# Last feed-forward of a hybrid block: a chunk over four rounds, with the norm on ScalarE and two low halves on GpSimd

**Profile.** The page is one execution under the profiler, slowest core; times in us unless marked ns, Lnnn a source line. Parts: engine busy times, 40 slices in busy tenths (PEclk is TensorE's granted clock), DMA queues, the critical chain, the costliest instruction groups (busy, mean ns, idle before and its releaser), DMA issues. The chain is left out here.

```text
span 6306.6 us, 148338 instructions
## 1 busy us (share of the span) xinstructions
PE 5711.6 (91%) x58240; PEld 3139.5 (50%) x58240; DVE 4653.1 (74%) x7917; ACT 4259.2 (68%) x7858; POOL 4189.3 (66%) x4596
## 2 busy tenths in 40 slices
PE   5888888886999999999999999999999999999677
PEld 3444444442555555555555555555555555554445
DVE  6888888885767766676767677667777677775999
ACT  4545455552777777777777777777777777776454
POOL 3444444444888888888888888888888888885111
PEclk9888898986999999999999999999999999999888
DMA  1221222225777777777777777777777777774332
GB/s 54 64 82 62 82 63 81 72 69 157 216 221 220 217 223 221 219 222 222 221 218 220 223 220 220 221 222 220 219 220 221 220 220 222 222 217 148 123 111 87
DMA packets 835630, 1101.26 MB, mean 175 GB/s; under 512 B 69937, under 2 KB 780661, under 8 KB 834933
## 3 DMA queue, kind: packets, MB, share of 16 engines
q1 hardware_dynamic: 834932, 1091.77, 56.8%
HBM read 568.20 MB, written 523.23 MB: 173 GB/s over the span
## 5 line engine op out<-in xcount | busy, mean ns | idle before, releaser
L1075 DVE TENSOR_REDUCE at_mx_sb<-at_mx 128x1 f32<-128x512 f32 x4096 | 2634.0, 685 | 1153.1 <-PE at_mx L1151 1152.9
L997 ACT ACTIVATE at_p<-at_st 128x512 f32<-128x512 f32 x4096 | 2226.2, 596 | 425.7 <-PE at_st L1121 395.3
L972 POOL TENSOR_TENSOR at_pos<-at_win,at_one 128x384 f16<-128x384 f32 x2048 | 1697.3, 829 | 626.3 <-DMA at_win<-scr_tab 623.4
L974 POOL TENSOR_TENSOR at_pos<-at_win,at_pos 128x384 f16<-128x384 f32 x2048 | 1882.4, 919 | 160.7
L991 ACT ACTIVATE at_tab<-at_tab_bank 128x384 f32<-128x384 f32 x2048 | 1008.8, 493 | 628.8 <-PE at_tab_bank L1163 599.4
L1185 PE MATMUL at_o<-at_p,at_v 128*32 128x256 f32 x16384 | 1309.0, 391 | 0.2
L1138 PE MATMUL at_mx<-at_k,at_q 55*128 55x128 f16 (+3 forms) x6912 | 1029.2, 292 | 2.1 <-DVE at_mx_sb L1075 0.9
L1110 PE MATMUL at_st<-at_q,at_k 55*128 55x512 f16 (+3 forms) x6912 | 1017.4, 295 | 0.8 <-ACT at_p L997 0.2
L1121 PE MATMUL at_st<-at_ident_h,at_pos 128*128 128x128 f16 x11264 | 967.0, 219 | 0.0
L1121 PEld LDWEIGHTS at_st<-at_ident_h,at_pos 128*128 128x128 f16 x11264 | 737.2, 98 | 75.1 <-issue 57.2
L1163 PE MATMUL at_tab_bank<-at_wt,at_q 51*128 51x384 f16 x2048 | 675.9, 330 | 92.8 <-DMA at_q<-scr_far 29.8
(11 more groups left out here) (185 smaller groups left out, 6415.5 us busy)
## 6 DMA issues: line engine op xcount, KB each, us to landing
scr_tab<-at_tab SPq DMA_DIRECT2D x1024, 384.0 KB, 3.5
at_win<-scr_tab SPq DMA_DIRECT2D x1024, 384.0 KB, 4.2
at_k<-scr_k SPq DMA_DIRECT2D x768, 64.0 KB, 2.9
scr_v<-pj_vp SPq DMA_DIRECT2D x32, 1024.0 KB, 5.3
at_v<-scr_v SPq DMA_DIRECT2D x128, 256.0 KB, 3.1
pj_xl<-in_x SPq DMA_DIRECT2D x32, 512.0 KB, 6.2
scr_x<-pj_xb SPq DMA_DIRECT2D x32, 512.0 KB, 3.0
at_q<-scr_q SPq DMA_DIRECT2D x256, 64.0 KB
```

The source lines that it names most:

```text
L972: pool.tensor_tensor(part[:, 0:TW], src[:], one[:].to_broadcast([P, TW]), ALU.mult).then_inc(tab_hi, 1)
L974: pool.tensor_tensor(part[:, LO:WW], src[:], part[:, 0:TW], ALU.subtract).then_inc(tab_lo, 1)
L997: act.activation(pt[s % PTS][:, hh * CH:(hh + 1) * CH], st[unit(n, s, hh) % RING][:], ACT.Exp)\
L1075: dve.tensor_reduce(mx[i // NT][:, kh, hh * NT + i % NT:hh * NT + i % NT + 1], mx_bank[unit(p, w, hh) % RING][:], AX_X, ALU.max, negate=True)\
```

**Starting point.**

| | before |
|---|---|
| median of 3 runs | 6303.85 us (6295.54 to 6304.75) |
| profiled execution, its own time | 6308.36 us |
| its span | 6306.6 us |
| busy over the whole span: PE, DVE, ACT, POOL | 91%, 74%, 68%, 66% |
| end of the span's 40 slices, PE | ...9999677 |
| the same, DVE | ...7775999 |
| the same, POOL | ...8885111 |
| the same, granted TensorE clock | ...9999888 |

**Reference program.**

```python
def _layernorm(x, axis=-1, eps=1e-05):
    m = jnp.mean(x, axis=axis, keepdims=True)
    v = jnp.var(x, axis=axis, keepdims=True)
    return (x - m) / jnp.sqrt(v + eps)

# the feed-forward (B, T, C = 16, 1024, 256)
x_prev = jnp.concatenate([jnp.zeros((B, 1, C), x.dtype), x[:, :-1, :]], axis=1)
xr = mu_r * x + (1.0 - mu_r) * x_prev
xk = mu_k * x + (1.0 - mu_k) * x_prev
r = jax.nn.sigmoid(jnp.einsum('btc,dc->btd', xr, W_r))
k = jnp.einsum('btc,dc->btd', xk, W_k)
k_act = jnp.square(jax.nn.relu(k))
out = r * jnp.einsum('btc,dc->btd', k_act, W_v)

# the layers
x = x + recurrence(_layernorm(x))
x = x + ffn(_layernorm(x))
x = x + attention(_layernorm(x))
x = x + ffn(_layernorm(x))
```

**Change tried.** In `finish` a chunk now goes through four rounds: in round r the sum, statistics and norm of chunk r, the mix and high halves of chunk r-1, the k and r products and the low half of ka of chunk r-2, and the v product, gate and output of chunk r-3. There are 35 rounds for 32 chunks. ScalarE applies the norm as `rstd*x + shift`, with the shift (-mean*rstd) made by a small VectorE instruction; there is one buffer for the normalized chunk instead of two. GpSimd makes the low halves of xk and xr. The sum has six buffers instead of four, and one semaphore counts the stores. In the shared helpers the mix now waits for the earlier low halves before xk too, and the gate is a method of its own, which `project` calls just ahead of the output.

```diff
--- before.py
+++ after.py
@@ -53,6 +53,7 @@
 HALF = S // 2
 PTS = 4
 TGS = 4
+FXB = 6
 
 
 R_ONE = 3 * HD
@@ -133,13 +134,16 @@
 class Norm:
 
 
-    def __init__(self, m, tag, low=False):
+    def __init__(self, m, tag, low=False, on_act=False):
         self.stats = [m.sb(f"{tag}_stats{c}", [P, NT, 6]) for c in range(2)]
         self.mv = [m.sb(f"{tag}_mv{c}", [P, NT, 2]) for c in range(2)]
         self.ve = [m.sb(f"{tag}_ve{c}", [P, NT]) for c in range(2)]
         self.rstd = [m.sb(f"{tag}_rstd{c}", [P, NT]) for c in range(2)]
         self.gap = m.sb(f"{tag}_gap", [P, 1])
-        self.xn = [m.sb(f"{tag}_xn{c}", [P, NT, D]) for c in range(2)]
+        self.xn = [m.sb(f"{tag}_xn{c}", [P, NT, D]) for c in range(1 if on_act else 2)]
+        if on_act:
+            self.shift = [m.sb(f"{tag}_shift{c}", [P, NT]) for c in range(2)]
+            self.shift_done, = m.sems(f"{tag}_shift_done")
 
         self.stats_done, self.rstd_done, self.norm_done, self.tr_ready, self.tr_copied = m.sems(" ".join(
             f"{tag}_{n}" for n in "stats_done rstd_done norm_done tr_ready tr_copied".split()))
@@ -162,6 +166,19 @@
         pool.wait_ge(self.rstd_done, u * 2 + 1)
         pool.tensor_tensor(self.rstd[c][:], self.ve[c][:], minus_half[:], ALU.pow).then_inc(self.rstd_done, 1)
 
+    def dve_shift(self, dve, u, c):
+
+        dve.wait_ge(self.rstd_done, u * 2 + 2)
+        dve.scalar_tensor_tensor(self.shift[c][:], self.mv[c][:, :, 0], -1.0, self.rstd[c][:], ALU.mult, ALU.mult)\
+           .then_inc(self.shift_done, 1)
+
+    def act_apply(self, act, u, c, src):
+
+        act.wait_ge(self.shift_done, u + 1)
+        for t in range(NT):
+            act.activation(self.xn[0][:, t, :], src[:, t, :], ACT.Identity, bias=self.shift[c][:, t:t + 1],
+                           scale=self.rstd[c][:, t:t + 1]).then_inc(self.norm_done, 1)
+
     def dve_apply(self, dve, u, c, src):
 
         dve.wait_ge(self.rstd_done, u * 2 + 2)
@@ -175,7 +192,7 @@
         for f in range(NF):
             free(f)
             for t in range(NT):
-                tr = pe.transpose(banks[f][:, t * P:(t + 1) * P], self.xn[c][:, t, f * P:(f + 1) * P], ident[:])
+                tr = pe.transpose(banks[f][:, t * P:(t + 1) * P], self.xn[c % len(self.xn)][:, t, f * P:(f + 1) * P], ident[:])
             tr.then_inc(self.tr_ready, 1)
 
     def act_copy(self, act, u, c, banks, dst):
@@ -194,10 +211,10 @@
 class Ffn:
 
 
-    def __init__(self, m, tag, tr_banks, banks, v_banks, w):
+    def __init__(self, m, tag, tr_banks, banks, v_banks, w, on_act=False):
 
         self.w, self.tr_banks, self.banks, self.v_banks = w, tr_banks, banks, v_banks
-        self.ln = Norm(m, tag)
+        self.ln = Norm(m, tag, on_act=on_act)
 
         self.xt = [m.sb(f"{tag}_xt{c}", [P, NF, CH + 1]) for c in range(2)]
         self.diff = m.sb(f"{tag}_diff", [P, NF, CH])
@@ -237,8 +254,7 @@
            .then_inc(self.diff_done, 1)
         dve.wait_ge(self.diff_done, u + 1)
         for dst, mu in ((self.xk, self.w["mu_k"]), (self.xr, self.w["mu_r"])):
-            if dst is self.xr:
-                wait_pos(dve, self.lo_done, u * 2)
+            wait_pos(dve, self.lo_done, u * 2)
             for f in range(NF):
                 dve.scalar_tensor_tensor(dst[:, f, :], self.diff[:, f, :], mu[:, f:f + 1],
                                          self.xt[c][:, f, 0:CH], ALU.mult, ALU.add).then_inc(self.mixed, 1)
@@ -304,7 +320,7 @@
 
         token_major(pe, self.v_banks, self.w["wv"], self.ka2, self.v_ready, free, *self.waits(pe, u, 2))
 
-    def dve_out(self, dve, u, x):
+    def dve_gate(self, dve, u):
 
         for h in range(2):
             dve.wait_ge(self.r_done, u * 2 + h + 1)
@@ -312,6 +328,8 @@
             dve.scalar_tensor_tensor(self.rv[:, 2 * h:2 * h + 2, :], self.tr[:, 2 * h:2 * h + 2, :], 1.0,
                                      self.v_banks[h][:].rearrange("p (t d) -> p t d", t=2),
                                      ALU.add, ALU.mult).then_inc(self.rv_done, 1)
+    def dve_out(self, dve, u, x):
+
         dve.wait_ge(self.rv_done, u * 2 + 2)
         dve.scalar_tensor_tensor(x[:], self.rv[:], 0.5, x[:], ALU.mult, ALU.add).then_inc(self.x_done, 1)
         dve.wait_ge(self.x_done, u + 1)
@@ -653,6 +671,7 @@
                 if on[2]:
                     split(u - 2, kh, kl, kh_done, kl_done, v["bk"], k_stored, bank[4:6])
                 if on[1]:
+                    ffn.dve_gate(dve, u - 1)
                     ffn.dve_out(dve, u - 1, xb[1 - c])
                 if nxt >= 1:
                     ln1.dve_low(dve, u + 1, bank[2:4], lnt)
@@ -1255,24 +1274,24 @@
         minus_half = m.sb("fi_minus_half", [P, NT])
         xl = [m.sb(f"fi_xl{c}", [P, NT, D]) for c in range(2)]
         at = [m.sb(f"fi_at{c}", [P, NPR, NT, HP * HD]) for c in range(2)]
-        xb = [m.sb(f"fi_xb{i}", [P, NT, D]) for i in range(4)]
-        ffn = Ffn(m, "f2", bank[6:8], bank[0:4], bank[4:6], {"wr": w["ffn_wr"], "wk": w["ffn_wk"], "wv": w["ffn_wv"], **v})
+        xb = [m.sb(f"fi_xb{i}", [P, NT, D]) for i in range(FXB)]
+        ffn = Ffn(m, "f2", bank[6:8], bank[0:4], bank[4:6], {"wr": w["ffn_wr"], "wk": w["ffn_wk"], "wv": w["ffn_wv"], **v},
+                  on_act=True)
         w_loaded, consts_set, x3_done = m.sems("f2_w_loaded f2_consts_set x3_done")
         w_copied, w_split = m.sems("f2_w_copied f2_w_split")
         x_loaded = m.sems("x2_loaded0 x2_loaded1")
-        out_stored = m.sems(" ".join(f"out_stored{i}" for i in range(4)))
+        out_stored, = m.sems("out_stored")
         loads = [(w32[n], rows(a[n])) for n in w_names] + [(v[n], a[n]) for n in v] + [(ident, a["ident"])]
         w_all = 16 * len(loads)
         nu = nb * NC
 
+        LAST = 3
+
         def rounds(eng, body):
 
 
-            def at(u):
-                body(u, u // 2, u % 2, u % 4, lambda d: (u + d) // 4, nu - 1 - u)
-
-            for u in range(nu):
-                at(u)
+            for r in range(nu + LAST):
+                body(r, lambda lag: 0 <= r - lag < nu)
 
         block = ctx.enter_context(nc.Block())
 
@@ -1292,35 +1311,34 @@
 
             load_x(0, 0)
             load_x(0, 1)
-            for u in range(2, 4):
-                sp.wait_ge(x3_done, u - 1)
-                load_x(1, u - 2)
-
-            def body(u, b, c, s, gen, nxt):
-                if nxt >= 4:
-
-                    sp.wait_ge(x3_done, u + 3)
-                    load_x(b + 2, c)
-                sp.wait_ge(ffn.x_done, u + 1)
-                sp.dma_start(a["out"][b, c * CH:(c + 1) * CH, :].rearrange("(t p) d -> p t d", p=P), xb[s][:])\
-                  .then_inc(out_stored[s], 16)
+
+            def body(r, on):
+                if on(-2):
+                    sp.wait_ge(x3_done, r + 1)
+                    load_x(r // 2 + 1, r % 2)
+                if on(3):
+                    u = r - 3
+                    sp.wait_ge(ffn.x_done, u + 1)
+                    wait_pos(sp, out_stored, u * 16)
+                    sp.dma_start(a["out"][u // 2, u % 2 * CH:u % 2 * CH + CH, :].rearrange("(t p) d -> p t d", p=P), xb[u % FXB][:])\
+                      .then_inc(out_stored, 16)
 
             rounds(sp, body)
-
-            for sem in out_stored:
-                sp.wait_ge(sem, 16 * (nu // 4))
+            sp.wait_ge(out_stored, 16 * nu)
 
         @block.gpsimd
         def _(pool):
             pool.memset(minus_half[:], -0.5).then_inc(consts_set, 1)
             pool.memset(eps[:], EPS).then_inc(consts_set, 1)
             pool.wait_ge(consts_set, 2)
-            ffn.ln.pool_rstd(pool, 0, 0, eps, minus_half)
-            ffn.ln.pool_rstd(pool, 1, 1, eps, minus_half)
-
-            def body(u, b, c, s, gen, nxt):
-                if nxt >= 2:
-                    ffn.ln.pool_rstd(pool, u + 2, c, eps, minus_half)
+
+            def body(r, on):
+                if on(2):
+                    ffn.low(pool, r - 2, 1)
+                if on(0):
+                    ffn.ln.pool_rstd(pool, r, r % 2, eps, minus_half)
+                if on(1):
+                    ffn.low(pool, r - 1, 0)
 
             rounds(pool, body)
 
@@ -1329,21 +1347,25 @@
             act.wait_ge(w_loaded, w_all)
             split_weights(act, None, w32, w, w_copied, w_split, None, act)
 
-            ffn.act_input(act, 0, 0)
-            ffn.act_high(act, 0, 0)
-            ffn.act_high(act, 0, 1)
-
-            def body(u, b, c, s, gen, nxt):
-                ffn.act_k(act, u)
-                ffn.act_square(act, u)
-                if nxt >= 1:
-                    ffn.act_input(act, u + 1, 1 - c)
-                ffn.act_high(act, u, 2)
-                wait_pos(act, ffn.rv_done, u * 2)
-                ffn.act_r(act, u)
-                if nxt >= 1:
-                    ffn.act_high(act, u + 1, 0)
-                    ffn.act_high(act, u + 1, 1)
+            def body(r, on):
+                if on(1):
+                    ffn.act_input(act, r - 1, (r - 1) % 2)
+                if on(3):
```

(87 more changed lines are left out.)

**Estimate beforehand.** VectorE was taken to bound the last feed-forward: 10.5 us of work plus 2.2 us lost beside GpSimd made 12.7 us a chunk, 45 us saved, some 6 us given back: 6304 - 39 = 6265 us, range 6222 to 6298.

**After the run.** New time over old: 0.9985, so close to no change.

| | before | changed |
|---|---|---|
| median of 18 runs of each | 6305.2 us (6295.11 to 6310.01) | 6295.36 us (6284.71 to 6299.8) |
| ratio, 95% interval | | 0.9985 (0.9978 to 0.9992) |
| span of the profiled execution | 6306.6 us | 6292.5 us |
| start of the last VectorE instruction of `attend` to the end of the last sum | 476.8 us | 472.6 us |

A forecast was written before the change was run, and what follows sets the result against it.

The forecast's parts named there:

- VectorE is the bound: In the last feed-forward VectorE bounds, busy 98.50 of 100 us before, 14.1 us a chunk, and still bounds after the change.
- Work taken off VectorE, 3.7 us, and 10.5 us left: Per chunk, four norm instructions (1.35 us) and two low halves (1.22 us each) leave VectorE; a 0.1 us shift comes on.
- A GpSimd half is not free: A low half takes 2.13 us on GpSimd and slows VectorE instructions with two SBUF operands beside it, not the PSUM-reading gate.
- The size of that term, 2.2 us a chunk: VectorE's loss beside GpSimd's halves: 1.7 us for the second, beside SBUF instructions, and 0.5 us for the first, mostly beside the gate.
- The period, 12.7 us: A last feed-forward chunk takes 10.5 + 2.2 = 12.7 us, 1.4 us less, saving 45 us over 32 chunks.
- The strongest case that the prediction named against itself: Halves wholly beside SBUF sums (3.4 us), lower clock, ScalarE-chain waits of 1 us a round: 15.0 us a chunk, about 6338 us; slower 0.08.
- More rounds to fill and drain, +6 us: In the last feed-forward, three more rounds to fill and drain give back some 6 us of the saving.
- Norm on ScalarE, 1.4 us a chunk: ScalarE gains four 256-wide norm instructions at 0.35 us each, going from 7.3 to 8.7 us a chunk.

**Why the prediction was wrong: the turns on SBUF cost more than it allowed for.**

The main cause of the outcome: GpSimd's two subtractions took 3.5 us a chunk from VectorE, about as much as the change had taken off it (3.6 us), so the average period of the last feed-forward hardly moved, from 14.20 to 14.15 us. That the two came out so nearly equal is chance: without a fixed beat, the distances from one final sum to the next ran from 12.6 to 16.4 us. With both low halves on VectorE and the rest of the change kept, the kernel took 6258.76 us instead of 6295.36 us, and the period was 12.93 us. With idle subtractions on GpSimd added to that, which no other engine waited for, it took 6382.29 us. With idle memsets in their place it took 6260.21 us.

- **VectorE is the bound: right.** It was busy 98.5 of 100 us before and 98.7 of 100 us after. In the run with both halves on VectorE it was busy 98.6 us of 100 too.
- **Work taken off VectorE, 3.7 us, and 10.5 us left: right within 0.2 us.** The rows it used add up to 3.8 us (1.39 for the norm's four instructions, where it wrote 1.35, and 2 x 1.22), and counted from one start to the next, as VectorE's instructions overlap a little, to 1.29 + 2 x 1.14 = 3.6 us. With nothing held up, 12.93 us less the two halves' 1.14 us each (the distance from one to the next instruction behind it) leaves 10.65 us.
- **A GpSimd half is not free, and it holds VectorE's instructions with two SBUF operands while the gate, reading PSUM, goes on: right.** The mean lengths are 2532 ns against 1225, 1801 against 1218, 1695 against 1225 and 1267 against 155 ns, while the gate kept 676 ns. The Trainium skill says so too, in "SBUF — State Buffer", section "Who interferes with whom": a VectorE instruction with two SBUF inputs contends with a GpSimd instruction that reads SBUF, whichever is first holds the shared pair for its whole length, and one that only writes does not contend. The traces here agree in each of the three: the sum is held until GpSimd ends (3.15 us), GpSimd is held behind VectorE (3.22 us against 2.13), and beside 1.80 us memsets VectorE's instructions stayed at 1.22 us.
- **The size of that term, 2.2 us a chunk: this is the step that failed.** It measured about 3.5 us: (2.645 - 1.225) + (1.768 - 1.218) + (1.679 - 1.225) + (1.267 - 0.155) = 3.54 us, from the means of 5880 us to the end. The prediction priced a half that falls wholly beside such instructions at 0.8 of its 2.13 us, 1.7 us for that of xr, from one overlap of 0.77 us that cost 0.63. That overlap was not slowed by a share: the sum waited for GpSimd's end and then took 1.08 us of its usual 1.22. So what is spared is about 0.14 us each time, not a fifth, and an instruction held for nearly a whole half waited 1.8 to 1.95 us. It priced the half of xk at 0.5 us, in the belief that the gate would cover it. But the shift stands just ahead of the gate in VectorE's order, and both its operands are in SBUF. In one round it was caught and waited 1.95 us for four numbers in each partition, with the gate behind it; in another it slipped in ahead, and the final sum was caught instead, for 0.65 to 1.7 us. The half of xr then caught the first sum (1.9 us) or the half of ka (1.8 us). As the order stands, only the gate, 1.27 us, lies free beside a subtraction of 2.13 us. The statistics might be another such place: in `project` those of the first norm took their usual 1.39 us though they began 0.98 us before the end of a GpSimd product. An order that sets gate and statistics side by side was not tried.
- **The period, 12.7 us: wrong by that term.** 10.65 + 3.54 = 14.2 us, and 14.15 us was measured. Over 32 chunks the missing 1.4 us are 46 us. The strongest case that the prediction named against itself had 3.4 us a chunk in this place, and that part came true; its other two parts, a lower clock and waits of 1 us a round over ScalarE, did not (granted clock 0.86 before and after, and at most 0.9 us of idle time before any group of VectorE's instructions in 300 us).
- **More rounds to fill and drain, +6 us: wrong in sign.** From the start of the last feed-forward to its first output it took 8.4 us more, but from the final sum of chunk 28 to the end 11.1 us less: the ends are 2.7 us shorter instead of 6 us longer. The last rounds have no sums, norms and mixes left to do, so the outputs come 11.1, 7.3 and 5.2 us apart.
- **Norm on ScalarE, 1.4 us a chunk: too low, without effect.** Its four instructions took 58.0 us in 28 chunks, 2.07 us a chunk. ScalarE was busy 66.6 of 100 us and its chain did not set the period, as the 12.93 us of the run with both halves on VectorE show.

Of the 9.8 us that were measured, the last feed-forward shows 4.2. The rest lies in stages whose instructions the change leaves as they were, but for one wait, ahead of xk, in the feed-forward of `project`. Put alone into the kernel before, that wait gave a ratio of 0.9996 (0.9987 to 1.0004). Whether the remaining 5.6 us come from it or are scatter between executions is not settled: the last feed-forward began between 5811.0 and 5821.2 us in the five profiled runs with that wait, and at 5826.5 us in the only one without it.

**What to carry to other kernels.**

Before moving a pass from VectorE to GpSimd, compare what VectorE gives up with what it will wait: here a 1024-wide subtraction was worth 1.14 us on VectorE, and on GpSimd it took about 1.8 us from VectorE (3.54 us for two), so moving the two lost 36.6 us although GpSimd had been busy only 17.8 of 100 us. Look in VectorE's order at what stands beside the moved pass, the smallest instructions included, since a four-element one waits as long as a large one. With both low halves kept on VectorE the same restructuring gave 0.7% instead of 0.16%. There the period fell by 1.2 to 1.3 us, which is the norm's 1.29 us that had gone to ScalarE, less 0.08 us for the shift; the move to ScalarE without the four rounds was not tried.

**What the runs showed of the hardware that was not expected.**

The wait is part of the held instruction's own length in the profile, and not idle time before it: VectorE looks 98.7% busy while a quarter of its time (3.5 of 14.15 us) is waiting. Busy time that stays the same with fewer instructions (141 for 178) is the sign of it.

It goes the other way as well, and the profile before already held it. GpSimd's addition of a constant to four variances in each partition took 0.20 us beside an idle VectorE in `project`, and 1.09 us in `finish`, where it starts inside VectorE's difference. Nor is it only instructions with two tensors in SBUF that are held. The norm on VectorE reads one tensor, with a mean and a factor for each partition; its four instructions took 3.18 us when they started just behind a GpSimd subtraction, and 1.36 us elsewhere. From the timelines of the kernel before:

```profile
621.38 0.20 POOL L161 TENSOR_TENSOR ln_ve<-ln_mv,pj_eps 128x4 f32<-128x4 f32 x1 [0.92 <-DVE ln_mv L156]
...
622.64 2.13 POOL L262 TENSOR_TENSOR f_ka<-f_ka 128x1024 f16<-128x1024 f32 x1
622.71 3.18 DVE L169 TENSOR_SCALAR ln_xn<-pj_xl,ln_mv,ln_rstd 128x256 f32<-128x256 f32 x4 [1.41 <-POOL ln_rstd L163]
...
638.83 1.36 DVE L169 TENSOR_SCALAR ln_xn<-pj_xb,ln_mv,ln_rstd 128x256 f32<-128x256 f32 x4
...
6100.92 1.19 DVE L236 TENSOR_TENSOR f_diff<-f_xt 128x1024 f32<-128x1024 f32 x1
...
6101.09 1.09 POOL L161 TENSOR_TENSOR f_ve<-f_mv,fi_eps 128x4 f32<-128x4 f32 x1 [11.47 <-DVE f_mv L156]
```

That the addition ends with the difference (6102.18 against 6102.11 us) fits the turns of the other runs. Neither pair was tried by itself.
